# Unread TensorE products in the gaps around the routing of a mixture-of-experts stage

### What is the reference?

```python
# B=2, S=128 tokens each, D=512; E=8 experts, TOPK=2, F=2048; all float32
xn = _layernorm(x)                                # 256 tokens x 512
gate_logits = jnp.einsum('bsd,de->bse', xn, gate_kernel)
weights, selected_experts = jax.lax.top_k(gate_logits, 2)
weights = jax.nn.softmax(weights)
# every (token, choice) row goes to its expert e:
layer_3 = (silu(row @ w0[e]) * (row @ w1[e])) @ wo[e]
out = sum over the two choices of weights * layer_3
x = x + out
```

### What does the change do?

A helper `keep_clock(n)` issues n float32 products of `ones` with `iota` (128x128 by 128x128) into bank 7 of PSUM, which nobody reads. It is called six times: 5 products ahead of the first block's transposes, 15 after the first block's logits, 10 after the second block's logits, 2 before the first gather, 4 after it and 2 after the transposes that follow. The wait for the constants moves to the front. The signal that the logits are ready stays at the last product of the logits, ahead of the 10. None of these products stands behind a wait for the result that the next true product needs; they go in program order ahead of that wait.

```diff
 def pe_moe(pe, m):
     pe.wait_ge(m.gate_in, 16)
+    pe.wait_ge(m.consts_in, 48)
+
+    def keep_clock(n):
+        for _ in range(n):
+            pe.matmul(m.bank[7][:, 0:P], m.ones[:], m.iota[:], start=True, stop=True)
+
+    keep_clock(5)
     for b in range(B):
         pe.wait_ge(m.xn2_ready, b + 1)
         pe_transpose4(pe, m, m.bank[2 + b], [m.xn_tok[:, b, k * P:(k + 1) * P] for k in range(KT)], m.ident[:]).then_inc(
...
             last = pe.matmul(m.bank[4][:, b * E:(b + 1) * E], m.xn_T[:, k, b * P:(b + 1) * P], m.gate_sb[:, k, :],
                              start=k == 0, stop=k == KT - 1)
-    last.then_inc(m.logit_mm, 1)
-
-    pe.wait_ge(m.consts_in, 48)
+        if b == B - 1:
+            last.then_inc(m.logit_mm, 1)
+        keep_clock((15, 10)[b])
+
     pe.wait_ge(m.routed_done, 1)
...
+    keep_clock(2)
     gather(0)
+    keep_clock(4)
     gathered_by_feature(0)
+    keep_clock(2)
     pe.wait_ge(m.xg_done, 1)
     up(0, 0)
```

### What does the profiler show before the change?

How to read it: one execution, slowest core, us unless ns; L and a number is a source line. 1 busy time by engine, 2 the same in 40 slices (tenths; PEclk the granted TensorE clock), 3 DMA queues, 4 the chain that set the end, 5 groups by cost and what they waited for, 6 DMA issues and landing times.

```text
span 1199.4 us, 18844 instructions
## 1 busy us (share of the span) xinstructions
PE 1137.9 (95%) x7262; PEld 785.5 (65%) x7263; DVE 639.3 (53%) x1144; ACT 532.8 (44%) x905; POOL 46.8 (4%) x14
## 2 busy tenths in 40 slices
PE   4999899999988999999999999999699999999987
PEld 4885677875678878987898789888333333333332
DVE  4307872138948887888788878877411111111111
ACT  4213672215767755774577457843221212212111
POOL 2210001300030000000000000000000000000000
PEclk9999999999999999999999999999699999999989
DMA  8000021000036334623562356247305509969995
GB/s 308 19 1 1 2 97 46 1 1 1 2 142 250 111 141 176 254 105 140 201 230 103 153 197 237 87 178 293 160 0 211 208 29 360 422 241 400 421 422 240
DMA packets 28667, 197.54 MB, mean 165 GB/s; under 512 B 3664, under 2 KB 4176, under 8 KB 4944
## 3 DMA queue, kind: packets, MB, share of 16 engines
q1 hardware_dynamic: 28624, 196.95, 42.5%
HBM read 196.42 MB, written 0.52 MB: 164 GB/s over the span
## 4 chain that ended last, share of the span: by engine, by line
PE 81%; DVE 8%; ACT 4%; DMA 3%; issue 3%; SPq 0%; DVEq 0%; ACTq 0%
PE bank L79 15%; PE bank L81 14%; PE bank L80 14%; PE bank L1685 14%; PE bank L1713 7%; PE bank L585 6%; PE bank L610 3%; DMA raw<-w_stream 3%; PE bank L1220 2%; PE bank L633 2%; DVE s_own L516 2%; DVE raw L516 1%; PE bank L1245 1%; PE bank L1647 1%; ACT w_hi L88 1%
## 5 line engine op out<-in xcount | busy, mean ns | idle before, releaser
L97 DVE TENSOR_TENSOR w_lo<-raw,w_hi 128x2048 fp32r<-128x2048 f32 x63 | 144.8, 2307 | 21.4 <-ACT w_hi L88 21.1
L88 ACT ACTIVATE w_hi<-raw 128x2048 fp32r<-128x2048 f32 x67 | 127.6, 1920 | 31.2 <-DMA raw<-w_stream 16.4
L1685 PE MATMUL bank<-piece,xg 128*64 128x512 f32 x520 | 141.1, 595 | 0.0
L79 PE MATMUL bank<-hT_hi,w_hi 128*128 128x256 f32 x384 | 109.4, 285 | 2.9 <-DVE hT_lo L994 2.9
L81 PE MATMUL bank<-hT_hi,w_lo 128*128 128x256 f32 x384 | 108.7, 283 | 0.0
L80 PE MATMUL bank<-hT_lo,w_hi 128*128 128x256 f32 x384 | 108.7, 283 | 0.0
L1685 PE MATMUL bank<-raw,xg 128*64 128x512 f32 x312 | 99.2, 632 | 5.9 <-DMA raw<-w_stream 5.4
L1713 PE MATMUL bank<-piece,hidden_T 128*64 128x512 f32 x416 | 94.4, 595 | 0.8 <-ACT hidden_T L1506 0.8
L1618 DVE TENSOR_TENSOR y_lo<-bank,y_hi 128x512 fp32r<-128x512 f32 x13 | 9.0, 692 | 154.3 <-ACT y_hi L1518 154.3
L542 DVE COPY v_all<-bank 128x512 f32<-128x512 f32 x32 | 22.1, 692 | 124.9 <-PE bank L81 124.9
L1609 DVE TENSOR_TENSOR hidden<-bank,silu 128x512 f32<-128x512 f32 x26 | 18.0, 692 | 119.2 <-PE bank L1685 119.2
(11 more groups left out here) (259 smaller groups left out, 2396.2 us busy)
## 6 DMA issues: line engine op xcount, KB each, us to landing
raw<-w_stream SPq DMA_DIRECT2D x96, 1024.0 KB, 4.8
piece<-w_stream SPq DMA_DIRECT2D x72, 1024.0 KB, 12.3
raw<-ctx_t SPq DMA_DIRECT2D x8, 1024.0 KB, 7.1
rows<-layer_rows SPq DMA_DIRECT2D x4, 1280.0 KB, 6.6
raw<-w_cross SPq DMA_DIRECT2D x4, 1024.0 KB, 6.2
v_all<-mask SPq DMA_DIRECT2D x1, 1024.0 KB, 6.9
x_res<-x SPq DMA_DIRECT2D x1, 512.0 KB, 3.5
out<-x_res SPq DMA_DIRECT2D x1, 512.0 KB, 2.8
```

What stands on the lines that cost most here:

```text
L79: pe.matmul(out, w_hi, m_hi, start=first, stop=False)
L88: act.activation(dst[:].rearrange("p k n -> p (k n)"), m.raw[:, s % RING, :], ACT.Copy).then_inc(m.hi_done[s % RING], 1)
L97: eng.tensor_tensor(l_[:].rearrange("p k n -> p (k n)"), m.raw[:, s % RING, :], h[:].rearrange("p k n -> p (k n)").bitcast(F32), ALU.subtr ...
L1685: last = pe.matmul(m.bank[group][strip(s), :], xg_rows(k), m.piece[2 * group + s][:, k, :], start=k == 0, stop=k == KT - 1, tile_position= ...
```

### How long did it take before?

| what | value |
|---|---|
| time, median of 3 runs | 1201.32 us (1200.41 to 1201.94) |
| the profiled execution's own time | 1201.28 us |
| its span | 1199.4 us |
| PE busy (TensorE products) | 1137.9 us, 95% |
| DVE, ACT busy | 639.3 us (53%), 532.8 us (44%) |
| chain that ended last | PE 81%, DVE 8%, ACT 4%, DMA 3%, issue 3% |

### What was predicted before the run?

The prediction took the routing to be bound by latency, with TensorE's own pieces at half clock. Savings of 5.6 us less 1.3 us of overrun gave net 4.3 us, so 1197.0 us, between 1194.8 and 1200.0.

### Faster or slower?

About level: a run takes 0.35% less time than it did.

| | before | changed |
|---|---|---|
| time, median of 20 runs | 1201.36 us (1199.72 to 1203.98) | 1196.55 us (1194.87 to 1201.75) |
| the profiled execution's own time | 1201.28 us | 1195.70 us |
| its span | 1199.4 us | 1193.7 us |

The changed kernel's time is 0.9965 of the time before, with a 95% interval of 0.9957 to 0.9974. That is 4.2 us less (3.1 to 5.2), and 4.8 us by the medians.

A forecast was written before the change was run, and what follows sets the result against it.

The forecast's parts named there:

- What full speed gives back: TensorE's products on the path, from the second block's transposes to the first up products: 5.6 us saved at full clock.
- the second transposes: Second block's transposes on TensorE: time halves from 1.12 us at full clock, 0.5 us saved.
- the logits: Second block's logits products: from 1.88 us to the 1.06 us of the first block's, 0.8 us saved.
- the ranking: Ranking products on TensorE after the second logits: about 0.5 us saved, estimated from the same clock ratio.
- the gather: Gather products on TensorE: time nearly halves from 1.97 us, 0.9 us saved.
- the turned rows: Transposes of the gathered rows on TensorE: 0.2 us saved of 0.69 us.
- up: First 32 up products: 9.81 us before, while 16 at full clock take 3.58; about 2.7 us saved.
- What the unread products overrun: Unread products in TensorE's gaps: 0.28 us each, somewhat longer than the gaps; 1.3 us charged in all.
- Whether the gain reaches the end: Behind up: TensorE releases everything, also the weight loads, so the net gain should reach the end in full.
- The strongest case for slower: Unread products don't hold the clock, take 0.56 us each and overrun; nothing saved, about 1208 us; slower had chance 0.07.

### Why was the prediction right?

The prediction was 1197.0 us (1194.8 to 1200.0), faster with a chance of 0.81; measured were 1196.55 us, and a ratio of 0.9965 (0.9957 to 0.9974).

**The main cause.** The kernel became faster because TensorE's clock no longer falls ahead of the first expert. Before, it was granted 1.00 (2.4 GHz) up to the 4.11 us of idleness ahead of the second block's transposes, fell to 0.50 (1.2 GHz) in it, and was back only inside the first up products (0.66 on average from 860 to 865 us, 1.00 behind). With the unread products it stays at 1.00 from 840 us on, and the same true products take less: the first 32 up products 7.09 us instead of 9.81, the gather 1.08 instead of 1.97, the second logits 1.06 instead of 1.88. The time from the first block's transposes to the first scatter shrank from 28.37 to 23.16 us, by 5.21 us. Two kernels show that it is the clock. With only the first 20 unread products the clock fell after all, behind the second logits, the up products took 9.06 us and the time was 1200.53 us, nearly that of before (0.9993, 0.9983 to 1.0004). With only the last 18 the clock fell as before, but was back ahead of up, which took 7.09 us, and the time was 1200.00 us (0.9983, 0.9973 to 0.9994). In these two the stretch was 2.02 and 2.63 us shorter than before, the time only 0.8 and 1.4 us by the medians; each stretch is of one execution, and the difference isn't explained. The Trainium skill, page "TensorE: Matmul & The Clock Gate", section "What's actually happening", says that the slow clock is the default state and that activity releases it; these traces agree, and show that products nobody reads count as such activity (0.70 on average from 850 to 855 us and then 1.00, while TensorE had mostly unread work).

**What full speed gives back.** Forecast were 0.5 us on the second transposes, 0.8 on the logits, 0.5 on the ranking, 0.9 on the gather, 0.2 on the turned rows and 2.7 on up, 5.6 in all. Measured were 0.45, 0.82, 0.58, 0.89, 0.31 and 2.74, together 5.79 us. Each term held within 0.11 us: the logits and up were priced from the same kind of instruction at either clock, and the others were estimated from rows at half clock.

**What the unread products overrun.** This was the mis-sized term. Forecast were 0.28 us for one unread product, taken from four transposes at half clock (1.12 us, their pipeline's tail included) and halved, and 1.3 us of overrun in all. In the changed kernel 15 take 3.59 us, 0.24 each, and 30 take 6.94 us, so that 15 more cost 3.35, or 0.22 each. So 15 fit, with 0.72 us of idleness left; 10 fit, with 0.21 left; 5 fit, with 0.20 left. The four behind the gather hold up the chain most, by 0.44 us: the step takes 0.88 us with them and 0.44 in the kernel without the last three groups. The two ahead of the gather cost 0.13 us. With 0.09 us lost ahead of the second transposes and 0.09 gained where the ranking starts, the net is 0.58 us against, not 1.3.

**Whether the gain reaches the end.** The forecast was in full. The lead of 5.21 us holds up to the wait for weights that begins at 1116.65 us before and at 1111.44 us after. The weights land 4.70 us earlier, 0.5 less, and the next true product starts that much earlier. That half microsecond is not shown to belong to the change: the transfer that is waited for there took 15.56 us before and 16.07 after, 15.23 to 17.20 in the eight profiles, and 16.41 and 15.23 in two executions of one and the same kernel. That delays do pass on was shown by 30 unread products in place of 15: the stretch grew by 2.41 us and the time by 1.8 us (by the ratios) to 3.3 (by the medians). The errors, 0.7 us too much for the overrun and 0.2 too little for the gain on one side, 0.5 us taken for granted at the end on the other, are opposite. So it is partly luck that the forecast net of 4.3 us lies so near the 4.2 (ratio) and 4.8 us (medians) measured.

**The profile shows more than the runs do.** The two profiled spans differ by 5.7 us. Of that, 0.95 us is the first group of up products behind the last wait for weights, 6.09 us before and 5.14 after. TensorE idles there for 4.85 us before and 4.80 us after, and the clock falls (a mean of 0.53 from 1160 to 1165 us before, 0.71 from 1155 to 1160 after). The change doesn't touch this place: in the other profiles the same 16 products took 5.15 to 6.63 us.

**The strongest case for slower** was that the unread products don't hold the clock, with 1208 us. It did not come about. Its sum was also off: at its own 0.56 us for one, the fifteen overrun 4.11 us by 4.3 and the four overrun 0.48 by 1.8, which is 6 us and not 4. And 0.56 was too much: at half clock ten unread products took 4.36 us, 0.44 each.

**What stays open.** 15 of the changed kernel's 20 times lie from 1194.87 to 1198.12 us and 5 from 1199.54 to 1201.75 us. A trace was kept of one execution in each set, and always of one of the lower times in the kernels with two clusters, but the mean granted clock over the whole span is on record for every execution. It was 0.984 to 0.988 in the executions of the kernel before, 0.989 to 0.991 in the two kernels that lose the clock in a part of the routing only, and 0.993 to 0.995 in all ten with 30 unread products in place of 15. In the changed kernel the three highest times (1200.40 to 1201.75 us) have 0.990 or 0.991, the other seventeen 0.993 to 0.995. Without the last three groups three of ten times lie below 1196 us, with 0.994 to 0.995, and seven above 1198 us, six of them with 0.991 or 0.992. So 3 of 20 executions lost the clock for longer with the last 8 unread products and 6 of 10 without (an eleventh, measured later, did not). That speaks for these 8, though without them up starts 0.53 us earlier where the clock holds, and though the ratio of 0.9973 (0.9961 to 0.9985) overlaps that of the change. A missing 0.003 is, by estimate, 3.6 of some 1197 us, or about 7 us at half clock. That it is lost in the routing isn't shown, since no trace of such an execution was kept.

The clock isn't the only cause of the spread. With 17 unread products in place of 15, 2 more ahead of each block's logits and 2 in place of 4 behind the gather, three of six times lie near 1195.3 us and three near 1198.4 us, with a mean clock of 0.993 to 0.995 in all six. With 30 in place of 15 the times go from 1198.33 to 1201.51 us at the same clocks. This second cause was not found.

### What carries over to other kernels?

Where TensorE waits in short gaps for steps of another engine, look at the granted clock as well as at the gaps: if it falls, the price is paid by the true products behind, and here the largest part of it (2.74 of 5.21 us) in the long run of up products behind the gaps. The gap to be filled is the whole thin stretch, not just its longest idleness: with the long one filled and 2.54 us left idle behind, the clock fell all the same. Size each group from products measured at the full clock, without the pipeline's tail, and no longer than the gap, since each one too many delays the program: fifteen more, of which 0.72 us still fitted, cost 1.8 to 3.3 us. One profile isn't enough to say that the clock is held: compare the mean clock of all executions.

### What did the runs show of the hardware?

- The clock fell although no idleness in the routing was longer than 2.54 us, where only the first 20 unread products stood: the mean clock was 1.00 from 845 to 850 us, with 2.55 us of busy products, and 0.61 in the next 5 us.
- It came back without any large product: with the last 18 unread products alone, float32 products of 128 columns ran from 849.03 us on, and the mean clock of 0.70 from 850 to 855 us, with 1.00 behind, puts the return at about 853 us by estimate.
- Executions of one kernel differ in how long the clock is low: without the last three groups of unread products the mean over the whole span was 0.994 to 0.995 in four of ten executions and 0.991 or 0.992 in six.
- The piece with half-clock products behind one and the same wait for weights is not the same in every execution: its 16 products took 5.14 to 6.63 us in eight profiles of seven kernels, and 5.15 and 5.81 us in two executions of one of them, where 16 at the full clock take 3.65. The Trainium skill, page "TensorE: Matmul & The Clock Gate", section "What's actually happening", says that the number of products that run at the slow clock varies from run to run of the same kernel; the two executions of one kernel agree.
